# A graph-attention and expert block on one core: layer norm, gate product and message product of the last stages rewritten

**Profile.** The page is one execution under the profiler, slowest core; times in us unless marked ns, Lnnn a source line. Parts: engine busy times, 40 slices in busy tenths (PEclk is TensorE's granted clock), DMA queues, the critical chain, the costliest instruction groups (busy, mean ns, idle before and its releaser), DMA issues.

```text
span 553.7 us, 7547 instructions
## 1 busy us (share of the span) xinstructions
PE 338.7 (61%) x2525; PEld 262.5 (47%) x2526; DVE 430.6 (78%) x1102; ACT 199.0 (36%) x385; POOL 174.7 (32%) x189
## 2 busy tenths in 40 slices
PE   0636967879787686864568777766863755705000
PEld 0423644657456373642346555756762754704000
DVE  4679889798998987777776689897785595583596
ACT  2426566485655643321222142441340440400000
POOL 2043101011010102000000777777777777700400
PEclk9999967565555555555555555767776757656555
DMA  8200000000000000300001110000100010000012
GB/s 219 90 1 1 0 1 0 0 0 1 1 0 1 0 0 2 34 1 1 0 0 26 16 9 9 9 9 9 9 9 8 9 9 9 10 1 2 2 26 51
DMA packets 21472, 8.12 MB, mean 15 GB/s; under 512 B 17493, under 2 KB 21045, under 8 KB 21173
## 3 DMA queue, kind: packets, MB, share of 16 engines
q1 hardware_dynamic: 17077, 6.20, 4.9%
q0 software_dynamic: 4352, 1.40, 3.0%
HBM read 5.82 MB, written 1.77 MB: 14 GB/s over the span
## 4 chain that ended last, share of the span: by engine, by line
DVE 35%; POOL 26%; PE 21%; issue 10%; ACT 4%; DMA 1%; SPq 1%; DVEq 0%; POOLq 0%; ACTq 0%
POOL room L594 22%; DVE room L1195 10%; DVE room L1196 8%; PE ps L834 4%; PE ps L845 3%; PE ps L1050 3%; PE ps L946 2%; PE ps L1014 2%; DVE y_all L393 2%; DVE dense L1301 2%; PE ps L935 1%; POOL n1a L608 1%; DVE room L1548 1%; PE ps L964 1%; PE ps L898 1%
## 5 line engine op out<-in xcount | busy, mean ns | idle before, releaser
L594 POOL DMA_INDIRECT room<-node_records,idx x136 | 139.1, 1023 | 133.0 <-DMA idx<-sorted_src 91.9
L1195 DVE TENSOR_TENSOR room<-room 128x128 f32<-128x128 f32 (+3 forms) x223 | 88.0, 395 | 5.8
L1196 DVE TENSOR_TENSOR room<-room 128x128 f32<-128x128 f32 (+3 forms) x223 | 86.9, 390 | 0.0
L845 PEld LDWEIGHTS ps<-w_sb,hh 128*128 128x128 f32 x256 | 58.2, 324 | 7.3 <-issue 5.2
L845 PE MATMUL ps<-w_sb,hh 128*128 128x64 f32 x256 | 58.7, 410 | 0.0
L1050 PE MATMUL ps<-room,dense 128*128 128x144 f32 x272 | 50.0, 355 | 11.6 <-DVE room L1548 11.6
L1050 PEld LDWEIGHTS ps<-room,dense 128*128 128x128 f32 x272 | 47.1, 250 | 12.2 <-DVE room L1548 12.2
L570 POOL TENSOR_SCALAR var<-var 128x4 f32<-128x4 f32 x8 | 3.4, 423 | 155.6 <-ACT sq L677 155.6
L1034 PE MATMUL ps<-idn_b,room 128*128 128x128 bf16 x136 | 16.2, 313 | 29.4 <-DVE room L1475 28.2
L779 ACT CAST dense<-room 128x2176 f32<-128x2176 bf16 x8 | 33.6, 4206 | 0.0
L935 PE MATMUL ps<-idn,dense 128*128 128x128 f32 x64 | 16.1, 410 | 26.9 <-ACT dense L703 26.9
(11 more groups left out here) (296 smaller groups left out, 733.8 us busy)
## 6 DMA issues: line engine op xcount, KB each, us to landing
room<-node_records,idx POOLq DMA_INDIRECT x136, 2.4
room<-edges SPq DMA_DIRECT2D x2, 1024.0 KB, 8.0
x_sb<-x SPq DMA_DIRECT2D x1, 896.0 KB, 6.5
out<-t_sb SPq DMA_DIRECT2D x2, 352.0 KB, 3.1
node_records<-tab SPq DMA_DIRECT2D x1, 320.0 KB, 7.7
out<-t_sb SPq DMA_DIRECT2D x1, 320.0 KB, 2.9
w_sb<-w SPq DMA_DIRECT2D x1, 256.0 KB, 2.9
win<-w_in_t SPq DMA_DIRECT2D x1, 192.0 KB, 2.6
```

What stands on the lines that cost most here:

```text
L594: pool.indirect_dma_start(rec_all[:, g * CH + c, :], None, node_dram, bass.IndirectOffsetOnAxis(idx[:, g, c:c + 1], 0)).then_inc(rec_in[g] ...
L845: mm = nc.tensor.matmul(psZ[:, 2 * t + c, e % 2, :], hh[:, e % 2, c, t * P:(t + 1) * P], w2_sb[:, e * C:(e + 1) * C], start=False, stop=Tr ...
L1195: v.tensor_tensor(olo, lo, hi, first).then_inc(sort_step, 1)
L1196: v.tensor_tensor(ohi, lo, hi, second).then_inc(sort_step, 1)
```

**Old kernel.**

| | us |
|---|---|
| median of 3 runs | 554.49 |
| profiled execution, its time | 555.65 |
| its span in the profile | 553.7 |
| VectorE busy | 430.6 (78%) |
| TensorE matmuls busy | 338.7 (61%) |
| ScalarE busy | 199.0 (36%) |
| GpSimd busy | 174.7 (32%) |
| granted TensorE clock, mean | 0.628 |
| power of 32 columns on GpSimd, L608, x1 | 5.46 |
| gamma, beta, sum over heads and scaling, L1671 to L1675, start to end | 3.13 |
| product with the gates, L393, three parts | 3.09, 2.83, 3.09 |
| one table load of ScalarE | 1.283 |
| VectorE's last instruction ends | 549.44 |

**Reference program.**

```python
e = leaky_relu(a_src[src] + a_dst[dst], 0.2)
ee = exp(e - segment_max(e, dst)[dst])
alpha = ee / (segment_sum(ee, dst)[dst] + 1e-16)
agg = segment_sum(h[src] * alpha[:, :, None], dst).reshape(M, 16) + b_gat
mu = agg.mean(-1); var = ((agg - mu) ** 2).mean(-1)
scores = ((agg - mu) * rsqrt(var + LN_EPS) * ln_gamma + ln_beta).reshape(M, HEADS, EXPERTS).mean(1)
topk_s, topk_i = top_k(scores, 2)
w = softmax(topk_s)
for ei in range(4):
    g = where(topk_i == ei, w, 0.0).sum(-1)
    out = out + g[..., None] * (gelu(x @ W1[ei] + b1[ei]) @ W2[ei] + b2[ei])
t = t + out
```

**Patch.** Five edits.

- Last stage: the mean of squares goes to ScalarE, which takes the square root of (sum/16 + eps) with one activation, and VectorE takes the reciprocal; before, GpSimd scaled it and raised it to the power -0.5. A one-column square root stands ahead of the wait.
- The product with gamma and the sum over the heads stand ahead of that wait on the uncentred scale; the reciprocal, and beta summed over the heads once at the start (`beta4`), are applied to the 4 sums instead of the 16 values.
- The starting ranks are set once on GpSimd at the start (`rank0`), in place of four memsets in the last stage.
- ScalarE multiplies the last part's 11 tiles with their gates, one activation per tile and expert (44), while VectorE does the first two parts.
- The product into `rhs2` is made in two instructions, of 8 and 9 columns, each releasing its scatter products.

```diff
         def _(pool):
             step(nc.gpsimd.memset(neghalf[:, :], -0.5))
+            step(nc.gpsimd.memset(eps[:, :], LN_EPS))
+            for e in range(EXPERTS):
+                step(nc.gpsimd.memset(rank0[:, :, e:e + 1], float(EXPERTS - 1 - e)))
...
-            def last_rs():
-                step.n = steps_before
-                pool.wait_ge(fin_var, 1)
-                step(nc.gpsimd.tensor_scalar(n1b[:, :], n1b[:, :], 1.0 / NF, LN_EPS, ALU.mult, ALU.add))
-                nc.gpsimd.tensor_tensor(n1a[:, :], n1b[:, :], neghalf[:, :], ALU.pow).then_inc(fin_rs, 1)
...
             def top_weights():
+                nc.scalar.activation(eps[:, 1:2], eps[:, 0:1], ACT.Sqrt)
+                act.wait_ge(fin_var, 1)
+                nc.scalar.activation(n1b[:, :], n1b[:, :], ACT.Sqrt, bias=eps[:, 0:1], scale=1.0 / NF).then_inc(fin_rs, 1)
                 act.wait_ge(fin_exp2, 1)
                 nc.scalar.activation(n4b[:, :, :], n4b[:, :, :], ACT.Exp).then_inc(fin_e2, 1)
+                act.wait_ge(gates, 1)
+                for t in range(*OUT_PARTS[-1]):
+                    for e in range(EXPERTS):
+                        g = nc.scalar.activation(y_all[:, t, e * C:(e + 1) * C], y_all[:, t, e * C:(e + 1) * C], ACT.Copy,
+                                                 scale=n4b[:, t, e:e + 1])
+                g.then_inc(gated_by_act, 1)
...
-                    hold(pe, rhs2_done, nth(s, g))
                     hold(pe, oh_cast, nth(s, g))
+                    hold(pe, rhs2_done, nth(s, g) * 2 - 1)
                     scatter(g, 0, HALF)
                     if counting:
                         counts(counts_of(g, 1))
+                    hold(pe, rhs2_done, nth(s, g) * 2)
                     scatter(g, HALF, CH).then_inc(scat, 1)
...
+            step(v.reduce_sum(beta4[:, :], row[:, ROW_BE:ROW_BE + NF].rearrange("p (e h) -> p e h", h=HEADS), AX))
             bias_parts()
...
-                v.tensor_tensor(rhs2, bcast(psHot, 3, MSG), bcast(msg[:, :, :], 2, WIN),
-                                ALU.mult).then_inc(rhs2_done, 1)
+                for cs in (slice(0, HALF), slice(HALF, CH)):
+                    v.tensor_tensor(rhs2[:, cs], bcast(psHot[:, cs, :], 3, MSG), bcast(msg[:, cs, :], 2, WIN),
+                                    ALU.mult).then_inc(rhs2_done, 1)
...
                 v.reduce_sum(n1b[:, :], agg[:, 0:TILES, 0:NF], AX).then_inc(fin_var, 1)
+                step(v.tensor_tensor(nod16[:, :, :], nod16[:, :, :], bcast(row[:, ROW_GA:ROW_GA + NF], 1, TILES), ALU.mult))
+                step(v.reduce_sum(n4d[:, :, :], nod16[:, :, :].rearrange("p t (e h) -> p t e h", h=HEADS), AX))
                 dve.wait_ge(fin_rs, 1)
-                step(v.tensor_tensor(nod16[:, :, :], nod16[:, :, :], bcast(n1a[:, :], 2, NF), ALU.mult))
-                step(v.tensor_tensor(nod16[:, :, :], nod16[:, :, :], bcast(row[:, ROW_GA:ROW_GA + NF], 1, TILES), ALU.mult))
-                step(v.tensor_tensor(nod16[:, :, :], nod16[:, :, :], bcast(row[:, ROW_BE:ROW_BE + NF], 1, TILES), ALU.add))
-                step(v.reduce_sum(n4d[:, :, :], nod16[:, :, :].rearrange("p t (e h) -> p t e h", h=HEADS), AX))
+                step(v.reciprocal(n1a[:, :], n1b[:, :]))
+                step(v.tensor_tensor(n4d[:, :, :], n4d[:, :, :], bcast(n1a[:, :], 2, EXPERTS), ALU.mult))
+                step(v.tensor_tensor(n4d[:, :, :], n4d[:, :, :], bcast(beta4[:, :], 1, TILES), ALU.add))
                 step(v.tensor_scalar(n4d[:, :, :], n4d[:, :, :], 1.0 / HEADS, None, ALU.mult))
-                for e in range(EXPERTS):
-                    step(v.memset(n4a[:, :, e:e + 1], float(EXPERTS - 1 - e)))
                 for d in range(1, EXPERTS):
                     ge = n4c[:, :, 0:EXPERTS - d]
                     step(v.tensor_tensor(ge, n4d[:, :, 0:EXPERTS - d], n4d[:, :, d:EXPERTS], ALU.is_ge))
-                    step(v.tensor_tensor(n4a[:, :, d:EXPERTS], n4a[:, :, d:EXPERTS], ge, ALU.add))
+                    rank = rank0 if d == 1 else n4a
+                    if d == 1:
+                        step(v.tensor_copy(n4a[:, :, 0:1], rank0[:, :, 0:1]))
+                    step(v.tensor_tensor(n4a[:, :, d:EXPERTS], rank[:, :, d:EXPERTS], ge, ALU.add))
...
+                dve.sem_inc(gates, 1)
                 for part, (t0, t1) in enumerate(OUT_PARTS):
-                    gated(v, step, t0, t1)
+                    last = part == len(OUT_PARTS) - 1
+                    if last:
+                        dve.wait_ge(gated_by_act, 1)
+                    gated(v, step, t0, t1, last)
                     dve.sem_inc(out_ready[part], 1)
```

More of the change, by code:

```diff
@@ L170, in build @@
         neghalf = sb("neghalf", [P, TILES])
+        eps = sb("eps", [P, 2])
+        beta4 = sb("beta4", [P, EXPERTS])
+        rank0 = sb("rank0", [P, TILES, EXPERTS])
         y_all = sb("y_all", [P, TILES, EXPERTS * C])
@@ L298, in build @@
         out_ready = [sem(f"out_ready_{n}") for n in "abc"]
-        fin_var, fin_rs = sem("fin_var"), sem("fin_rs")
+        fin_var, fin_rs, gated_by_act = sem("fin_var"), sem("fin_rs"), sem("gated_by_act")
         bank_a, bank_b = ([ps[:, 2 * c + b, :] for c in range(2)] for b in range(2))
@@ L387, in build, with gated @@
         OUT_PARTS = ((0, 11), (11, 21), (21, TILES))
-        def gated(lib, step, t0, t1):
+        def gated(lib, step, t0, t1, multiplied=False):
             tiles = slice(t0, t1)
             yv = y_all[:, tiles, :].rearrange("p t (e c) -> p t e c", e=EXPERTS)
-            step(lib.tensor_tensor(yv, yv, bcast(n4b[:, tiles, :], 3, C), ALU.mult))
+            if not multiplied:
+                step(lib.tensor_tensor(yv, yv, bcast(n4b[:, tiles, :], 3, C), ALU.mult))
             step(lib.tensor_tensor(yv[:, :, 0:2, :], yv[:, :, 0:2, :], yv[:, :, 2:4, :], ALU.add))
@@ L600, in _ @@
             turns = pool.value_load(cnt_i[0:1, 6:7], min_val=1, max_val=TURNS)
-            steps_before = step.n
-            def last_rs():
-                step.n = steps_before
-                pool.wait_ge(fin_var, 1)
-                step(nc.gpsimd.tensor_scalar(n1b[:, :], n1b[:, :], 1.0 / NF, LN_EPS, ALU.mult, ALU.add))
-                nc.gpsimd.tensor_tensor(n1a[:, :], n1b[:, :], neghalf[:, :], ALU.pow).then_inc(fin_rs, 1)
-            later_turns(pool, turns, gather, last_rs)
+            later_turns(pool, turns, gather)
         @block.scalar
@@ L818, in _ @@
             pe.wait_ge(s_const, 16 * NCONST)
-            pe.wait_ge(pool_step, 5)
+            pe.wait_ge(pool_step, 10)
             z16 = zf[:, 0:P // 2].bitcast(BF16)
```

**Estimate beforehand.** The prediction took the last stage as one serial VectorE chain, so nearly all removed there shortens the kernel. It summed 6.2 + 0.4 + 2.6 + 2.1 - 0.25 = 11.0 us, so 543.4 us, range 541.8 to 545.4.

**Effect.** New time over old: 0.9775, so faster.

The changed kernel takes 541.72 us (median of 6, 540.33 to 543.5) where the one before takes 554.54 us (median of 6, 552.7 to 555.02): ratio 0.9775, 95% interval 0.9756 to 0.9794, so 12.8 us less by the medians. The profiled execution took 540.33 us with a span of 538.4 us, 15.3 us under the span before. It was the fastest of its six, and the profiled execution of the kernel before (555.65 us) was slower than all six of its timed ones, so the two traces show about 2.5 us more than the medians do.

What follows compares the result with a forecast made beforehand.

Steps and rivals of the forecast that it cites:

- The wait for the power: Last stage, norm: VectorE's 5.90 us idle for GpSimd's power disappears, and 3.13 us behind it shrink; saves 6.2 us.
- The memsets of the starting ranks: Last stage: taking the memsets of the ranks out of it saves another 0.4 us.
- Table loads: ScalarE: loads of 1.28 us for root and exponential should lie in its idle time ahead of its waits.
- The third gate product: Last stage, gates: VectorE drops 3.1 us; ScalarE's 44 activations take 11 to 14.7 us beside 13.0 of other work; 2.6 counted.
- The message product in two parts: TensorE's scatter products start 1.4 us earlier in the last group and 0.7 us in group 6; 2.1 us counted.
- In groups 3 to 6 the gather took everything: Groups other than 6 and the last: the gather sets the pace, so nothing comes of the divided message product.
- The start: Start of the kernel: the beta sum ahead of the first TensorE work costs about 0.25 us.
- The strongest way to the other side: Late exponential table load, activations of 428 ns each, earlier stages shifted some 10 us: 555.5 us; chance of slower 0.02.

**Why the prediction was nearly right, and where it was off.**

**The main cause.** The last stage is one chain on VectorE up to the last store, and the change takes 9.90 us out of it (40.23 to 30.33 us in the traces). With the last stage's edits alone the kernel took 544.39 us against 553.65 of the kernel before, 9.3 us, where the whole change gave 12.8. The divided message product alone gave 551.03 against 553.65, 2.6 us. The two add up to 11.9 us, and the interval of the whole change is 11.4 to 13.5.

**Where the time came out.** The prediction was 543.4 us, 541.8 to 545.4; the median is 541.72 us, 0.08 us below the range. The direction held, and so did the mechanisms of the last stage; the effect of the message product on TensorE's clock was left out. The gain was undersized: 11.0 us against 12.8.

**The wait for the power was to vanish and the operations behind it to shrink, 6.2 us: 6.47 measured.** The 3.13 us behind the wait, given as four operations, were five: the product with the inverse root, gamma, beta, the sum over the heads and the scaling. The sum isn't touched by that. VectorE stood idle 5.90 us for GpSimd's power; ScalarE's root took 0.32 us inside VectorE's two moved operations, and the wait is gone. With the power put back on GpSimd and all else left, VectorE was idle for 5.01 us and the kernel took 545.82 us against 553.65 of the kernel before, by the ratios 4.4 us more than the changed kernel. The memsets of the starting ranks, now done at the start: 0.4 foretold, 0.43 measured. In the computing of the gates, priced at nothing, VectorE lost 0.13 us: it starts the first output product 0.17 us late, behind the signal that now lets ScalarE begin.

**Table loads were to lie in ScalarE's idle time: they do.** Both (one for the root, one for the exponential), 1.28 us each, are over before their results are wanted; the exponential's runs from 509.91 to 511.19 and the activation starts at 515.80. The Trainium skill, "ScalarE: Activation LUTs", section "What ACT_TABLE_LOAD costs", gives 1283 ns for a load and about 1380 ns more for a drain. The load agrees with the trace; the root ends at 509.89 and the load starts at 509.91, so no drain shows there.

**The third gate product, done by ScalarE in 44 activations, was to save 2.6 of its 3.1 us: all 3.13 measured.** This term was undersized. The prediction put an activation at 0.25 to 0.33 us from one to the next, from one that also has a bias per partition; those with a scale alone came every 0.241 us (10.61 / 44). They began with VectorE's first output product, took 10.61 us where VectorE had 13.0 us of other work, and ended 2.4 us before it needed them. The Trainium skill, "ScalarE: Activation LUTs", the same section, states 186 ns plus 0.833 ns an element, about 93 ns for each per-partition operand, and an overlap of 93 ns. An estimate by that is 332 ns for one and 239 ns from one to the next; the trace shows 333 and 241.

**The message product in two parts was to save 2.1 us: this is the step that was wrong in part.** It counted only that TensorE starts its scatter products earlier: by 1.4 us in the last group (1.26 measured) and 0.7 in group 6 (0.89 measured). It took the products themselves to last as before. But in group 6 the 17 products fell from 6.56 to 4.92 us, as the granted clock rose from 0.5 (1.2 GHz) to 1.0 (2.4 GHz) 1.0 us after their start and not 4.4. In the last group they fell from 7.30 to 6.80. Before, TensorE paused for 0.72 us between the lookups ahead of them and the products; now it runs through. A kernel that released nothing earlier and only filled that pause with two f32 products had its scatter products at 4.78 us and took 551.89 us against 552.9 (ratio 0.9973, 0.995 to 0.9996). Filled with products of zeros that left 0.19 us idle, they stayed at 6.72 us and the time did not move (553.44 against 553.65); why this filling failed stays open. With the division, VectorE's update of the last node, which follows the products of group 6, ended early enough for GpSimd's gather for the last group to become the limit, 0.58 us of waiting, so not all of the 2.5 us won in group 6 reached the end. Before, the last node's update ended at 488.39 us and the last gather, issued at 483.77, would have landed about 486.43 (2.66 us from issue to VectorE's use, as after): 1.96 us were to be had. In groups 3 to 6 the gather took everything, as foretold: VectorE waited for it 1.3 to 5.8 us before and 2.1 to 5.8 after.

How much of the 2.6 us is clock and how much the earlier start stays open. The earlier start alone came to 2.2 us by the traces, both together, up to the gather's limit, to 3.7, and the interval of the timed gain is 0.9 to 3.6. The rise also moves from trace to trace: with a pause of 0.90 us put back into group 6 of the changed kernel the clock happened to be up already, the products took 4.40 us, and the time (541.64 us against 552.9, from four executions 5.8 us apart) could not be told from the changed kernel's. The Trainium skill, "TensorE: Matmul & The Clock Gate", section "What's actually happening", says that the number of matmuls run at the low clock varies between executions of one kernel. No two traces here are of one kernel; from group to group within the changed kernel's trace, where no group has a pause, the rise came 4.5 to 6.4 us after the start of the work, so it varies here too.

**The start was to lose 0.25 us to the sum of beta ahead of TensorE's first product: not told from nothing.** That sum took 0.17 us, but the constants had landed 0.13 us earlier in that execution, and TensorE's first product starts at 13.31 us, not 13.24. In all eight traces it starts at 13.3 to 13.6 us with the sum and at 13.1 to 13.4 without.

**The strongest way to the other side** needed a late table load, activations of 428 ns apiece and earlier stages shifted by some 10 us. None came. Its 555.5 us is no sum of its own terms either, which come to about 560 with the other savings kept (554.5 - 6.2 - 0.4 + 2.7 - 2.1 + 1.3 + 10), and no run shows anything like the 10 us: the first product moved by 0.5 us at most between any two traces.

**What to carry to other kernels.**

Where the end of a kernel is one chain on one engine, read what each step waits for: a small transcendental on a slow engine (5.46 us for 32 columns of power on GpSimd) is worth replacing by a root on ScalarE and a reciprocal on VectorE, and work that doesn't depend on it belongs ahead of the wait. Work lent to an idle engine was all but free here (0.13 us), because it ended before the owner came to it, so price it by its pace, not by the time of one. Where TensorE runs at the low clock, look for short pauses between bursts: handing over an operand in parts can close them, and an earlier rise of the clock can then add to what the hand-over gives, but only up to the next engine's limit.

**What was not expected of the hardware.**

- A pause of 0.72 us in TensorE's work, ahead of the clock's rise, went with a rise 7.2 to 9.6 us after the work began (19 of 22 groups with such a pause; in the other three the clock rose before or inside it); without a pause it was 3.2 to 6.5 us (32 of 32).
- Twenty products of zeros in bf16, 0.69 us, did not bring the rise forward (the scatter products behind them took 6.72 us, with 0.19 us of idle time left); behind two f32 products of 1.20 us in all they took 4.78 us. One trace each.
- The power on GpSimd grows with the columns: 4.80 us for 28 and 5.46 us for 32, one sample each; for 4 columns nine samples took 1.0 to 3.1 us, 1.07 in the median.
- GpSimd's scaling of 32 columns took 0.58 us while VectorE worked and 0.22 us while it stood idle, one sample each.
